# Attention weights times values in a transformer layer: another placing of the matmul groups in seven of eight steps

**Profiler page.** How to read it: one execution, slowest core, us unless ns; L and a number is a source line. 1 busy time by engine, 2 the same in 40 slices (tenths; PEclk the granted TensorE clock), 3 DMA queues, 4 the chain that set the end, 5 groups by cost and what they waited for, 6 DMA issues and landing times.

```text
span 510.3 us, 9583 instructions
## 1 busy us (share of the span) xinstructions
PE 504.0 (99%) x3712; PEld 253.8 (50%) x3712; DVE 401.6 (79%) x741; ACT 345.0 (68%) x631; POOL 157.8 (31%) x148
## 2 busy tenths in 40 slices
PE   8999999999999999999999999999999999999997
PEld 4665353333333333333334443333334379898987
DVE  7457789999999999999989899999980067566271
ACT  2443358888888889889886778999888851413040
POOL 3052900202013572020725808821120701830000
PEclk9999999999999999999999999999999999999999
DMA  8278000505225044052253505050000000101011
GB/s 276 66 109 129 22 1 2 62 3 63 33 33 63 11 56 62 3 63 32 34 90 140 62 2 63 3 64 0 2 2 2 0 1 2 41 1 42 0 43 41
DMA packets 12560, 21.99 MB, mean 43 GB/s; under 512 B 2274, under 2 KB 8964, under 8 KB 12036
## 3 DMA queue, kind: packets, MB, share of 16 engines
q1 hardware_dynamic: 11564, 20.14, 23.7%
q10 hardware_dynamic: 952, 1.25, 0.8%
HBM read 6.57 MB, written 2.10 MB: 17 GB/s over the span
## 4 chain that ended last, share of the span: by engine, by line
PE 98%; ACT 1%; issue 0%; DVE 0%; ACTq 0%
PE psum L778 26%; PE psum L750 23%; PE psum L742 18%; PE psum L762 11%; PE psum L664 6%; PE psum L709 3%; PE psum L675 3%; PE psum L615 2%; PE psum L688 2%; PE psum L698 1%; PE psum L653 1%; PE psum L717 1%; PE psum L630 1%; PE psum L682 1%; ACT probs L874 0%
## 5 line engine op out<-in xcount | busy, mean ns | idle before, releaser
L1030 DVE TENSOR_REDUCE neg_half<-psum 128x1 f32<-128x512 f32 x512 | 316.7, 681 | 21.9 <-PE psum L750 21.0
L874 ACT ACTIVATE probs<-psum 128x512 f32<-128x512 f32 x512 | 278.4, 598 | 45.5 <-PE psum L762 39.5
L762 PE MATMUL psum<-stack 49*128 49x512 f32 x512 | 185.4, 452 | 0.1
L750 PE MATMUL psum<-stack 48*128 48x512 f32 x512 | 179.9, 445 | 0.0
L778 PE MATMUL psum<-probs,v_sb 128*17 128x256 f32 (+1 forms) x1688 | 151.3, 430 | 0.2 <-ACT probs L874 0.2
L750 PEld LDWEIGHTS psum<-stack 48*128 48x128 f32 x512 | 73.3, 185 | 108.2 <-ACT probs L874 47.4
L762 PEld LDWEIGHTS psum<-stack 49*128 49x128 f32 x512 | 75.1, 184 | 15.1 <-ACT probs L874 10.1
L778 PEld LDWEIGHTS psum<-probs,v_sb 128*17 128x17 f32 x1688 | 28.0, 95 | 73.7 <-ACT probs L874 62.0
L544 POOL TENSOR_TENSOR rsum<-wq_sb,minus_one 128x16 f32<-128x16 f32 x8 | 23.3, 2911 | 117.8 <-ACT wq_sb L862 117.8
L882 ACT ACTIVATE hid_full<-psum,cols 128x512 f32<-128x512 f32 x32 | 21.7, 690 | 51.4 <-PE psum L742 51.4
L742 PE MATMUL psum<-w_high,stack 128*128 128x256 f32 x256 | 46.9, 283 | 0.0
(11 more groups left out here) (89 smaller groups left out, 399.4 us busy)
## 6 DMA issues: line engine op xcount, KB each, us to landing
stack<-parts SPq DMA_DIRECT2D x90, 128.0 KB, 4.4
w_sb<-in_L_cond_w SPq DMA_DIRECT2D x2, 1024.0 KB, 6.5
out_dram<-x_sb SPq DMA_DIRECT2D x8, 256.0 KB, 2.2
x_sb<-in_x SPq DMA_DIRECT2D x3, 512.0 KB, 7.2
stack<-parts SPq DMA_DIRECT2D x9, 64.0 KB, 2.5
x_sb<-in_x ACTq DMA_DIRECT2D x1, 512.0 KB, 3.7
attn<-in_L_cond_wt_attn ACTq DMA_DIRECT2D x1, 512.0 KB, 6.4
attn<-in_L_cond_wt_ffn SPq DMA_DIRECT2D x1, 512.0 KB, 8.3
```

The lines of the kernel that those rows point to most:

```text
L750: nc.tensor.matmul(psum[:, bank["M", unit, side, h], :], stack_side(p, h, KS, 0)[:, qc * P:(qc + 1) * P], stack_side(p, h, KS, 1)[:, side ...
L762: nc.tensor.matmul(psum[:, bank["E", step, j], :], stack_side(p, h, KS + 1, 1)[:, kc * P:(kc + 1) * P], queries[:, half, :, :], start=True ...
L874: nc.scalar.activation(probs[:, step % PROBS, j, :], psum[:, bank["E", step, j], :], ACT.Exp, scale=SCALE).then_inc(act_done, 1)
L1030: nc.vector.tensor_reduce(neg_half[:, p % 2, side, TB * h + qc:TB * h + qc + 1], psum[:, bank["M", unit, side, h], :], axis=AX_X, op=ALU.m ...
```

**Timings so far.**

- time, median of three: 514.45 us
- the profiled execution: 512.31 us, span 510.3 us
- granted TensorE clock, mean: 0.999
- PE busy: 504.0 us (99%)
- VectorE busy: 401.6 us (79%)
- ScalarE busy: 345.0 us (68%)
- PV matmuls (L778): 1688, from 75.0 to 408.1 us

**Task.**

```python
xn = _modulate(_layernorm(x, ln1_w, ln1_b), shift_a, scale_a)
q = (xn @ wq + bq).reshape(B, S, H, hd).transpose(0, 2, 1, 3)
k = (xn @ wk + bk).reshape(B, S, H, hd).transpose(0, 2, 1, 3)
v = (xn @ wv + bv).reshape(B, S, H, hd).transpose(0, 2, 1, 3)
scores = jnp.einsum('bhqd,bhkd->bhqk', q, k) / math.sqrt(hd)
attn = jax.nn.softmax(scores, axis=-1)
out = jnp.einsum('bhqk,bhkd->bhqd', attn, v)
out = out.transpose(0, 2, 1, 3).reshape(B, S, D)
x = residual + (out @ wo + bo)
residual = x
xn = _modulate(_layernorm(x, ln2_w, ln2_b), shift_f, scale_f)
h = jax.nn.gelu(xn @ w1 + b1, approximate=False)
x = residual + (h @ w2 + b2)
```

**Change tried.** A table gives, for each of the seven later steps of a couple of heads, the groups of PV as (at, first query, end). Remainders 1, 3 and 7 have what all had: halves behind the second couple and at the end. Remainders 2 and 6 have one whole group behind the third couple. Remainders 4 and 5 have halves behind the first couple and at the end. The table is used only where `in_halves(s)` holds; what that function says, and with it the moment at which ScalarE takes the sums, isn't touched. The planned banks follow the new order.

```diff
@@ -240,6 +240,8 @@
             last_step = TB * p + TB - 1
             sums_after.update({last_step + 1: (p, 1)} if in_halves(last_step) else {last_step: (p, 2)})
 
+        WEIGH = {1: [(2, 0, 256), (4, 256, 512)], 2: [(3, 0, 512)], 3: [(2, 0, 256), (4, 256, 512)], 4: [(1, 0, 256), (4, 256, 512)], 5: [(1, 0, 256), (4, 256, 512)], 6: [(3, 0, 512)], 7: [(2, 0, 256), (4, 256, 512)]}
+
         def sequence(s):
 
             unit, step = s + LEAD, s + AHEAD
@@ -258,7 +260,7 @@
             elif s % TB == 0:
                 weighing = [(2, slice(0, 512))]
             elif in_halves(s):
-                weighing = [(2, slice(0, 256)), (4, slice(256, 512))]
+                weighing = [(at, slice(x, z)) for at, x, z in WEIGH[s % TB]]
             else:
                 weighing = [(2, slice(0, 512))]
             for couple in range(4):
```

**After the run.** The kernel now needs 0.66% less time.

The changed kernel takes 510.67 us, median of five runs (508.74 to 510.7), the kernel before 514.21 us beside it (512.38 to 514.7). The ratio is 0.9934, 95% interval 0.9909 to 0.9959, which on the 514.45 us of the first measurement is 511.1 us. It is faster by 3.4 us, where 1.7 us was forecast.

The account below looks back on a forecast made before the run. TensorE was taken to set the pace, with VectorE close behind. 24 merged steps save 2.8 us, less 1.1 us lost, is 1.7 us: 514.45 - 1.7 = 512.8 us, between 510.8 and 515.2.

Parts of the forecast that it names:

- What bounds the kernel: Where the change acts, TensorE sets the pace, 98% of the chain that ended last; VectorE close behind, busy 19.81 of 20 us.
- The price of a merge: In each of 24 merged steps, two halves less one whole PV group save 0.11 to 0.12 us, about 2.8 us together.
- The share that is lost: Around whole groups, VectorE starves, falls behind and PE waits for a bank: an estimated 40% of the saving, 1.1 us.
- Setting halves apart: In 22 steps (remainder 4 or 5) the first half moves up one couple; matrix work stays the same, no saving counted.
- The way to slower: Three couples claim six of seven rotating banks; 46 steps each wait 0.1 us: net +1.8 us, 516.3 us; slower had chance 0.20.

**Why the prediction was right in its direction and half too small.**

**The main cause.** The change is faster because the 24 merged steps, in which one group of 512 queries replaces two of 256, spare TensorE a turn from the scores to the probabilities-times-values product (PV) and back. Each is worth 0.32 us: 0.13 us for the group of PV, 0.19 us for the stretch of scores. With the merges alone the kernel took 507.37 us against 512.56, and the attention loop, from the first to the last transposition of the row maxima in the trace, 316.3 us against 321.4. Of the 7.7 us that 24 x 0.32 would give, the change as made brought 3.8 us in the loop, 3.4 us in the median.

**What bounds the kernel: right in the main.** The prediction said that TensorE sets the pace, since it is 98% of the chain that ended last. Maxima over half of the columns on VectorE took only 0.6 us off the loop of the kernel before. ScalarE holds it up in one place, the second of a couple of heads' eight steps, where the exponentials come behind two copies of sums: 2.66 us instead of 2.45, some 2.1 us in all, as the runs with exponentials over half of the columns show.

**The price of a merge: mis-sized, and the step that failed.** It was given as two halves less one whole group, 2 x 0.55 - 0.99 = 0.11 to 0.12 us, 2.8 us for 24 steps. That measures the PV group and stops at the next score load. But the scores behind a PV group have a fixed price too: one, two and three couples of score tiles in a row take 0.43, 0.67 and 0.91 us. The right term was 0.32 us, 7.7 us in all. The step length shows it at once: a merged step with remainder 2 (the third of its eight) and the one behind it fell from 2.45 + 2.65 to 2.23 + 2.56 us, 0.31 us.

**The share that is lost: about half, and mostly to another engine.** The prediction lost 40% to VectorE, which it held to be almost full. In fact 3.9 of 7.7 us are lost. What hangs on VectorE accounts for 1.3 us: with maxima over half of the columns the change brings 5.1 us in the loop instead of 3.8. More than half of that is a single step of 3.19 instead of 2.45 us, in which TensorE waited for the row of maxima. The larger part hangs on ScalarE. Three score couples of a set-apart step (halves behind the first couple and at the end), one PV group and three couples of the merged step behind it give ScalarE six exponentials in one go (3.08 us), and the third couple waits for a bank: 1.18 us instead of 0.91. With exponentials over half of the columns in the changed kernel that step fell from 2.50 to 2.24 us; with maxima over half of the columns the gap stayed at 1.18 us. With both over half of the columns, the merged steps and those behind them gave the whole 7.7 us.

**Setting halves apart: no gain was forecast, and there is none.** Alone it left the kernel at 513.04 us against 512.56 (ratio 1.0002, 0.9988 to 1.0016). Beside the merges it costs 1.3 us of the loop: 1.3 us by the six exponentials and 0.7 us in the step that waited for the row of maxima, less some 0.6 us gained in the steps with remainder 4. The way to slower that the prediction named, three couples in a row waiting for a bank, is real: it happens in the merged step with remainder 6 (the seventh of its eight), at 0.27 us a time. It was priced at 0.1 us for 46 steps, 4.6 us, and bites in ten of them, some 2.7 us, so it cost part of the gain and not all of it.

**The sum.** 2.8 - 1.1 = 1.7 us stood for what is 7.7 - 3.9 = 3.8 us in the loop. Two terms were too small, and the too small loss hid part of the too small gain; that the forecast came as near as it did is owed in part to this luck. The median of 510.67 us lies 0.13 us below the lower bound of 510.8; the ratio of 0.9934, applied to 514.45 us, gives 511.1 us, inside it.

The Trainium skill, "TensorEngine Tiling (Array Packing)", section "PSUM Bottleneck", warns that after a fourfold speedup of TensorE by tiling, the copying out of PSUM may become the bottleneck. Here the merges took only about 1% off the time, yet the runs point the same way: the changed kernel's loop is 4.9 us shorter with exponentials over half of the columns. (2.1 us of a like kind lie in the step behind the sums, which waits in the kernel before as well.)

What stays open: how the 0.19 us of a stretch of scores splits into its parts. The numbers show a fixed price for each stretch, not what it consists of. It is also open whether another hand-out of the banks would do away with the wait that short exponentials did away with; that was not tried. Nor was it tested why the merges alone, at 5.0 us of the loop, stay short of 7.7 us.

**What to carry to other kernels.**

To price a split or a merge on TensorE, measure the full cycle, both the group that is merged and the other kind of work that it interrupts: the fixed price of restarting the interrupted stream (0.19 us here) was larger than that of the group itself (0.13 us). Then look at what the new order does to the readers of PSUM in bursts, not on average: ScalarE was busy for 17.6 of 20 us and still held TensorE up when six of its tiles came in one go. And test the parts of a table one by one, as one of them may take back what another gives: the merges alone were faster than the whole change (ratio 0.9903 against 0.9934, the loop 316.3 against 317.6 us).

**What the runs showed of the hardware.**

- The stretches of scores grew by a constant 0.24 us per couple (0.43, 0.67, 0.91 us) in all kernels of this study, although a single score matmul of 512 columns shows 0.39 to 0.51 us in the trace. The distance from the first load of one kind to the first load of the other is the number to plan with.
- The kernel's start varies by about 2 us between executions. Without the edit to the exponentials, which lengthens the start by itself, the first transposition of the maxima came at 60.1 to 61.0 us in the four traces whose clock stayed at its upper level there, and at 62.5 us in the two in which it fell to 1.2 GHz for 3.4 us. In both, TensorE had waited some 1 us for a load before it (1.14 and 0.99 us); with the set-apart steps alone it waited 1.02 us, and the clock stayed. The 2 us are more than half of the effect looked for. The mean granted clock of an execution, 0.997 or below against 0.999 or above, told the two groups apart, and the distance between two marks inside the trace was free of the difference.
